# Grouped pairs of slots in a token-tower kernel: transposed scores ahead of plain scores, weighted sums three chunks at a time, and new slots for all tasks

## The chip, the cores and the metric

The kernel runs on one core of one Trainium2 chip. The metric is device time in microseconds (us), the median of several runs. The core has the engines PE (TensorE, matmuls; its weight loads are listed apart as PEld), DVE (VectorE), ACT (ScalarE), POOL (GpSimd) and SP (which only issues transfers here). They run their own instruction lists in order and meet at semaphores. PE writes only to PSUM, which has eight banks.

## What is computed

64 sequences of 128 tokens pass through an embedding, one differential-attention layer with a residual, and a routed expert layer with a residual. Cut to what matters here:

```python
turns_x = turns[x]                                     # gather, 8 numbers a token
emb = einsum(turns_x ** [0..4], poly) + pos            # then layernorm, gamma, beta
q1,k1,v1 = qkv(h, W_qkv1);  q2,k2,_ = qkv(h, W_qkv2)   # 12 heads of 16, h = layernorm(emb)
attn1 = softmax(q1 @ k1.T * scale);  attn2 = softmax(q2 @ k2.T * scale)
out = (attn1 - lam * attn2) @ v1                       # then RMS norm, projection, residual
top = argmax(h @ Wg + bg);  y = gelu(h @ W1[top] + b1[top]) @ W2[top] + b2[top]
```

## The kernel before

The 64 sequences are worked in 32 groups of two (GB = 2, 256 tokens). A software pipeline runs over **steps**, from -4 to 36; at one step each engine works on several groups at once, each at another stage. A step has twelve **slots**. The order inside a step is written out by hand: every engine has a plan (lines 50 to 64) that gives each named task a slot and an offset, the group it works on relative to the step. `"KO1": (2, -2)` is slot 2, for the group two steps behind. Each engine's list is unrolled in Python, slot by slot.

The attention of a group is twelve **chunks** of four heads. A chunk needs:

- **plain scores** (line 779), four matmuls with 48 contraction rows into one of two banks `s_bank`; DVE takes the maximum of each row (line 1165);
- the negated maxima, transposed on PE (`NM0`, `NM1`), copied out by ACT (`nmT0`, `nmT1`) and put by SP as row 49 under the queries in SBUF;
- **transposed scores** (line 785), four matmuls with 49 rows into the only bank `t_bank`; ACT takes the exponential into one of four buffers `probs` (line 926);
- the **weighted sum** (line 803) of `probs` with V (`Vx`) or with lambda times V (`Vl`, made by POOL in the task `VL`) into the only bank `o_bank`. Three chunks fill the bank; ACT copies it out (`o0` to `o3`), PE transposes it (`KO0` to `KO3`), and DVE scales by the reciprocal of the sums (`c0` to `c3`, `m0`, `m1`) and subtracts (`oo0`, `oo1`).

In each slot PE issues the plain scores of one chunk and the transposed scores of another, matmul by matmul in turn (they lie in different halves of the rows), then the weighted sum of a third, then the tasks of the slot. LAG_S, LAG_T and LAG_PV (line 46) say how many slots behind the group's start each of the three runs.

The other tasks on PE: `F1`, `F2` powers and embedding, `F3` the transposed activations, `F4a` to `F6b` the query and key projections, `Va`, `Vb` the values, `KT`, `KPa`, `KPb` the output projection, `KG`, `GL` the gate, `RK` the rank of a token in its expert's list. They share four banks `misc`; `BANK_OF` names each one's bank, and `claim` (line 646) makes a task wait until the last user of its bank has been read, by the semaphore in `READ_BY`. On DVE a slot is: reciprocals, the small norm and gate steps, then the maxima, then the larger element-wise work (`slot_step`, line 1169). POOL's tasks in a step, in order: `R3`, `SO`, `rms`, `X3L`, `scatter`, `XL`, `R1`, `gather`, `H0`, `VL`, `PW`, `R2`; `gather` and `scatter` are two indirect DMAs each.

After the last step a second loop runs over 35 tiles of 256 routed tokens (`expert_step`), bounded by its own matmuls. The change touches it only in which banks it uses.

## Time and profile before

| what | value |
|---|---|
| median of 3 runs | 1041.79 us (1040.57 to 1050.79) |
| the profiled execution, its own time | 1046.02 us |
| its span, first to last instruction | 1044.3 us |
| busy share of the span | PE 85%, DVE 71%, ACT 62%, POOL 57% |
| mean granted TensorE clock (1.00 is 2.4 GHz) | 0.927 |

The page's slices show three parts: a start of some 77 us in which the engines fill up one after another, a dense part to about 700 us in which one group leaves the pipeline in each step, and, after a drain, the expert tiles from 787 us to the end.

### The profile page before, as it was taken

The page shows a single profiled execution, that of the slowest core. Times are in us where ns is not written, and L with a number is a line of the kernel's source. Part 1 is how long each engine was busy: PE and PEld are TensorE (multiplying, and loading weights), DVE is VectorE, ACT ScalarE, POOL GpSimd, SP SyncE. Part 2 cuts the span into 40 slices and gives each one's busy share as a digit, 9 for nine tenths or more (in the row PEclk, how much of TensorE's full clock was granted, in tenths as well). Part 3 has the DMA queues.
Part 4 walks back from the last instruction along what each step waited for, and adds up shares of the span by engine and source line. Part 5 has one row for each costly group of instructions (what it writes and reads, how often), then busy time and mean ns, then how long its engine had stood idle before and what let it go on. Part 6 is the DMA issues. An engine that isn't in the chain of part 4 may idle for free.

```text
span 1044.3 us, 35413 instructions
## 1 busy us (share of the span) xinstructions
PE 890.7 (85%) x11931; PEld 617.0 (59%) x11932; DVE 743.9 (71%) x2085; ACT 652.1 (62%) x1409; POOL 595.9 (57%) x1055
## 2 busy tenths in 40 slices
PE   1669999989899999899899999986519999999995
PEld 0435566555565566556555666554317787887784
DVE  2456888887888788788888888865365666666663
ACT  0316778777787688678777887865535445444441
POOL 5553677787788677687778777532431233223322
PEclk9757999999999899899999999978558999999998
DMA  3373656656575557565667675546332222222220
GB/s 80 60 93 89 121 101 115 136 103 116 107 142 110 103 111 142 103 111 104 139 119 117 119 137 113 121 89 165 97 126 90 77 93 89 77 89 93 86 78 9
DMA packets 157317, 108.85 MB, mean 104 GB/s; under 512 B 17652, under 2 KB 146790, under 8 KB 157174
## 3 DMA queue, kind: packets, MB, share of 16 engines
q1 hardware_dynamic: 141554, 79.94, 40.2%
q0 software_dynamic: 9504, 19.68, 5.7%
q10 hardware_dynamic: 6116, 7.36, 2.5%
q8 instruction: 86, 1.41, 0.7%
q14 instruction: 57, 0.47, 0.2%
HBM read 59.91 MB, written 47.20 MB: 103 GB/s over the span
## 4 chain that ended last, share of the span: by engine, by line
PE 70%; DVE 11%; issue 7%; POOL 3%; DMA 3%; ACT 3%; ACTq 0%; SPq 0%; DVEq 0%; POOLq 0%
PE s_bank L779 10%; PE o_bank L803 9%; PE misc L708 7%; PE s_bank L844 6%; PE misc L672 6%; PE o_bank L856 5%; PE misc L856 5%; PE misc L664 5%; PE misc L724 4%; DVE nm L1165 4%; PE t_bank L844 3%; PE misc L844 3%; PE misc L694 2%; DVE bst L1134 2%; PE t_bank L785 2%
## 5 line engine op out<-in xcount | busy, mean ns | idle before, releaser
L926 ACT ACTIVATE probs<-t_bank 128x512 f32<-128x512 f32 x384 | 228.0, 594 | 129.3 <-PE t_bank L785 122.6
L1165 DVE TENSOR_REDUCE nm<-s_bank 128x4 f16<-128x512 f32 x384 | 260.4, 678 | 66.9 <-PE s_bank L779 62.9
L779 PE MATMUL s_bank<-Ks_all,Qs_all 48*128 48x128 f16 x1536 | 155.6, 224 | 48.0 <-DVE nm L1165 19.2
L626 POOL DMA_INDIRECT out_dram<-xn,tokens x70 | 72.8, 1040 | 188.2 <-DVE xn L1402 177.5
L785 PE MATMUL t_bank<-Qs_all,Ks_all 49*128 49x128 f16 x1536 | 165.6, 226 | 6.5 <-DMA Qs_all<-nmT 5.2
L779 PEld LDWEIGHTS s_bank<-Ks_all,Qs_all 48*128 48x128 f16 x1536 | 93.0, 96 | 116.8 <-issue 66.1
L708 PE MATMUL misc<-xT,wqkv 128*128 128x256 f16 x960 | 148.2, 291 | 8.9 <-DVE qkl L1283 6.3
L708 PEld LDWEIGHTS misc<-xT,wqkv 128*128 128x128 f16 x960 | 83.8, 102 | 54.6 <-issue 28.8
L785 PEld LDWEIGHTS t_bank<-Qs_all,Ks_all 49*128 49x128 f16 x1536 | 92.5, 96 | 9.3 <-DMA Qs_all<-nmT 5.4
L867 ACT ACTIVATE xT<-misc 128x768 f16<-128x768 f16 x50 | 40.6, 811 | 86.6 <-PE misc L664 62.1
L576 POOL DMA_INDIRECT turn<-in_L_tok_turns_dram,idx x64 | 65.1, 1017 | 34.6 <-POOL idx L571 24.9
L803 PE MATMUL o_bank<-probs,Vl 128*17 128x128 f32 x1536 | 82.8, 289 | 0.1
L803 PE MATMUL o_bank<-probs,Vx 128*17 128x128 f32 x1536 | 82.2, 287 | 0.0
L1384 DVE CAST Qs_all<-probs 128x512 f16<-128x512 f32 x105 | 46.6, 443 | 48.7 <-ACT probs L1037 48.6
L867 ACT ACTIVATE qkh<-misc 128x512 f16<-128x512 f32 x96 | 57.2, 595 | 32.5 <-PE misc L708 32.5
L552 POOL DMA_INDIRECT routed<-row,slot_i x64 | 65.8, 1028 | 20.1 <-issue 17.7
L1386 DVE TENSOR_TENSOR Qs_all<-probs,Qs_all 128x512 f16<-128x512 f32 x105 | 73.0, 695 | 3.6
L1283 DVE TENSOR_TENSOR qkl<-misc,qkh 128x512 f16<-128x512 f32 x96 | 65.2, 680 | 14.6 <-ACT qkh L867 14.5
L724 PE MATMUL misc<-ident,ot 128*128 128x128 f32 x384 | 68.9, 290 | 2.4 <-DVE o L1258 1.4
L867 ACT ACTIVATE oT<-misc 128x768 f16<-128x768 f16 x49 | 39.6, 808 | 43.7 <-PE misc L664 43.7
L867 ACT ACTIVATE ot<-o_bank 128x384 f32<-128x384 f32 x128 | 61.6, 481 | 3.0 <-PE o_bank L803 3.0
L856 PE MATMUL o_bank<-Ks_all,Qs_all 128*128 x648 | 57.9, 247 | 0.0
(192 smaller groups left out, 1984.8 us busy)
## 6 DMA issues: line engine op xcount, KB each, us to landing
Qs_all<-qk_dram SPq DMA_DIRECT2D x192, 96.0 KB
Ks_all<-qk_dram SPq DMA_DIRECT2D x192, 96.0 KB
row<-routed SPq DMA_DIRECT2D x35, 400.0 KB, 3.1
qk_dram<-qkh SPq DMA_DIRECT2D x32, 256.0 KB
qk_dram<-qkl SPq DMA_DIRECT2D x32, 256.0 KB
qk_dram<-qkh SPq DMA_DIRECT2D x32, 128.0 KB
qk_dram<-qkl SPq DMA_DIRECT2D x32, 128.0 KB
hb<-in_L_ffn_W_dram ACTq DMA_DIRECT2D x1, 2304.0 KB, 22.0
```

The costliest lines, as they stand in the source:

```text
L626: pool.indirect_dma_start(out=out.rearrange("b s d -> (b s) d"), out_offset=bass.IndirectOffsetOnAxis(ap=tokens[:, c, j:j + 1], axis=0), i ...
L708: mm = pe.matmul(m[:, half * GT:half * GT + GT], wqkv[:, r, part, t * P:t * P + P], xT[:, k, :], start=i == 0, stop=i == len(TERMS) - 1)
L724: mm = pe.transpose(m[:, c * P:c * P + P], ot[w % 2][:, c * P:c * P + P], ident[:, :])
L779: mm = pe.matmul(s_bank[k % 2][:, i * P:i * P + P], Qs[at.par(off)][rows, p, n], Ks[at.par(off)][rows, p, n], start=True, stop=True)
L785: mm = pe.matmul(t_bank[k_t % TBANKS][:, i * P:i * P + P], Ks[at.par(off_t)][rows, p, n], Qs[at.par(off_t)][rows, p, n], start=True, stop= ...
L803: mm = pe.matmul(o_bank[w % OBANKS][32 * j:32 * j + HD + 1, (cc % 3) * P:(cc % 3) * P + P], (Vx if w % 2 == 0 else Vl)[c][:, b, head, :], ...
L844: mm = pe.matmul(bank_[:, (t - 2 * k) * GT:(t - 2 * k + 1) * GT], w1f[:, bass.ds(at_w, P)], xe[at.par(0, 2)][:, ck, :], start=i == 0, stop ...
L856: mm = pe.matmul(y_bank[c][:, j * D:j * D + D], hid[:, c, x, k, j * P:j * P + P], w2f[:, bass.ds(e_down * (2 * HT * D) + (w * HT + k) * D, ...
L867: nc.scalar.activation(dst, src, ACT.Copy).then_inc(done, 1)
L926: nc.scalar.activation(probs[k % 4][:, :], t_bank[k % TBANKS][:, :], ACT.Exp, scale=SCALE)\
L1165: V.tensor_reduce(nm[at.par(off)][:, b, k % 2, 4 * (cc // 2):4 * (cc // 2) + 4], s_bank[k % 2][:, :].rearrange("n (i m) -> n i m", i=4), A ...
L1386: V.tensor_tensor(hid[:, c, 1, 2 * k:2 * k + 2, :], g, hid[:, c, 0, 2 * k:2 * k + 2, :], ALU.subtract).then_inc(S["hl_set"], 1)
```

## The change

Slots are taken in pairs on PE. A pair issues, in this order: the transposed scores of two chunks into two banks `t_bank` (eight matmuls), the plain scores of two chunks into the two banks `s_bank` (eight matmuls), `F2` if it falls here, the weighted sums of three chunks in one go where `PV_PLAN` says so (four times a step), and the tasks of both slots. The pair of transposed scores waits until both exponentials of the pair before are done; the pair of plain scores waits until both maxima of the pair before are done. `t_bank` becomes two banks, `misc` three; `probs` has six buffers. Every task gets a new slot and many a new bank; four of them (`NM0`, `RK`, `NM1`, `GL`) lie in the upper part of a bank behind another task (`BESIDE`), and readers wait until both writers are done (`both_there`). On DVE a pair is: maxima, small steps of the first slot, maxima, larger work of the first slot, then small steps and larger work of the second. `gather` moves from behind `R1` to before `X3L` and `XL` on POOL. PE's wait for DVE's set-up of the constants (line 762) moves to the first weighted sum.

```diff
-TBANKS, OBANKS = 1, 1
-LAG_S, LAG_T, LAG_PV = 6, 17, 19
+LAG_S, LAG_T = 6, 18
+PROBS = 6
-PE_PLAN = {"F5b": (0, 1), "F1": (0, 3), "NM0": (1, -1), "F6a": (1, 1), "RK": (1, -5), "F6b": (2, 1), "KO1": (2, -2),
-           "KT": (3, -3), "F2": (3, 3), "KO2": (5, -2), "KG": (5, -4), "KPa": (5, -3), "Va": (6, 1),
-           "KPb": (6, -3), "F3": (7, 2), "NM1": (8, -1), "Vb": (8, 1), "KO3": (9, -2), "GL": (9, -4), "F4a": (9, 2),
-           "F4b": (10, 2), "KO0": (10, -1), "F5a": (11, 2)}
+PV_PLAN = {0: (10, -1), 1: (0, -2), 2: (4, -2), 3: (6, -2)}
+PE_PLAN = {"F1": (0, 3), "NM0": (1, -1), "KO0": (1, -2), "KO1": (2, -2), "F6a": (2, 1), "F6b": (2, 1), "Va": (3, 1), "Vb": (3, 1),
+           "F2": (4, 3), "RK": (4, -5), "KT": (5, -3), "KO2": (6, -2), "KG": (6, -4), "F3": (7, 2), "NM1": (7, -1),
+           "KO3": (8, -2), "KPa": (8, -3), "KPb": (8, -3), "GL": (9, -4), "F4a": (9, 2), "F4b": (9, 2), "F5a": (10, 2),
+           "F5b": (11, 2)}
...
+ACT_PLAN = {"xT": (8, 2), "qkh0": (10, 2), "qkh1": (0, 1), "qkh2": (3, 1), "nmT0": (1, -1), "nmT1": (8, -1), "o0": (11, -1),
+            "o1": (1, -2), "o2": (5, -2), "o3": (7, -2), "powersT": (1, 3), "oT": (6, -3), "v": (5, 1),
+            "sq0": (9, -2), "sq1": (11, -2), "oh": (0, -3), "x3h": (3, -4), "gT": (7, -4), "xh0": (2, 2),
...
+DVE_PLAN = {"m0": (3, -2), "m1": (8, -2), "oo0": (5, -2), "oo1": (10, -2), "st1": (6, 3), "ag1": (7, 3),
+            "ag2": (11, 3), "ag3": (10, -3), "qkl0": (11, 2), "qkl1": (0, 1), "qkl2": (4, 1), "c0": (1, -2),
+            "c1": (3, -2), "c2": (7, -2), "c3": (8, -2), "E1": (5, 3), "E2": (7, 3), "st2": (10, 3), "h1": (9, -3),
+            "st3": (9, -3), "xn3": (2, -4), "g1": (10, -4), "g2": (0, -5), "g3": (1, -5), "r1": (5, -5),
...
-POOL_PLAN = {"SO": (1, -3), "VL": (9, 1), "rms": (1, -3), "scatter": (4, -5), "R2": (11, 3), "XL": (5, 2), "R1": (5, 3),
-             "gather": (7, 4), "R3": (0, -4), "H0": (8, 3), "PW": (9, 4), "X3L": (2, -4)}
+POOL_PLAN = {"SO": (1, -3), "VL": (0, 0), "rms": (1, -3), "scatter": (7, -5), "R2": (11, 3), "XL": (5, 2), "R1": (7, 3),
+             "gather": (2, 4), "R3": (10, -3), "H0": (8, 3), "PW": (10, 4), "X3L": (4, -4)}
...
-MISC = 4
-BANK_OF = {"F1": 1, "NM0": 3, "NM1": 3, "F6": 0, "RK": 1, "KT": 2, "KO1": 3, "F2": 1, "KO2": 2, "KG": 0, "KP": 3, "V": 1,
-           "F3": 0, "KO3": 2, "GL": 3, "F4": 0, "F5": 2, "KO0": 3}
+MISC = 3
+BANK_OF = {"F1": 2, "NM0": 2, "KO0": 1, "KO1": 2, "F6": 0, "V": 1, "RK": 2, "F2": 2, "KT": 0, "KO2": 1, "KG": 2, "NM1": 0,
+           "F3": 0, "KO3": 1, "KP": 2, "GL": 2, "F4": 1, "F5": 0}
+ASIDE = GB * D
+BESIDE = {"NM0": "F1", "RK": "F2", "NM1": "F3", "GL": "KP"}
...
+                for slot in range(0, SLOTS, 2):
+                    off, k = chunk_of(slot, LAG_T)
+                    if at.active(off):
...
+                        ge(pe, S["p_ready"], at.val(off, NCH, k))
+                        for i in range(4):
+                            for a in range(2):
+                                rows, p, n = head_of(k + a, i, HD * 3 + 1)
+                                mm = pe.matmul(t_bank[a][:, i * P:i * P + P], Ks[at.par(off)][rows, p, n],
+                                               Qs[at.par(off)][rows, p, n], start=True, stop=True)
...
                     off, k = chunk_of(slot, LAG_S)
...
+                        ge(pe, S["s_used"], at.val(off, NCH, k))
...
+                    if PE_PLAN["F2"][0] == slot:
+                        task(at, "F2")
+                    for w in range(4):
+                        if PV_PLAN[w][0] == slot and at.active(PV_PLAN[w][1]):
+                            weighted(at, w, PV_PLAN[w][1])
                     for name in PE_TASKS:
-                        if PE_PLAN[name][0] == slot:
+                        if slot <= PE_PLAN[name][0] < slot + 2 and name != "F2":
                             task(at, name)
...
-                for slot in range(SLOTS):
-                    slot_step(at, slot)
+                for slot in range(0, SLOTS, 2):
+                    maxima(at, slot)
+                    begin(at, slot)
+                    maxima(at, slot + 1)
+                    finish(at, slot)
+                    begin(at, slot + 1)
+                    finish(at, slot + 1)
```

## Rows read from the trace of the kernel before

**Rows 1.** Windows by part: us, PE, PEld, DVE, ACT, POOL busy, clock, DMA share, GB/s.
```profile
77.40:136.50 59.10, 55.56 (x745) 34.63 (x745) 44.61 (x110) 39.99 (x89) 31.98 (x64) 0.86 0.48 100
136.50:653.20 516.70, 474.93 (x7354) 308.21 (x7345) 431.94 (x1321) 405.94 (x901) 397.23 (x743) 0.98 0.63 118
653.20:786.90 133.70, 84.04 (x1181) 52.77 (x1173) 77.88 (x239) 74.83 (x147) 49.51 (x74) 0.73 0.47 124
```

**Rows 2.** Windows of line 717 alone (two a step): us, PE, PEld, clock, DMA, GB/s.
```profile
136.50:653.20 516.70, 11.32 (x51) 4.67 (x50) 0.98 0.63 118
```

**Rows 3.** Windows, two single steps, the second one disturbed.
```profile
301.66:321.52 19.86, 18.71 (x302) 12.30 (x294) 17.23 (x55) 16.23 (x37) 16.32 (x31) 1.00 0.70 125
321.52:346.07 24.55, 21.27 (x303) 13.16 (x294) 18.24 (x55) 16.49 (x37) 17.01 (x33) 0.87 0.51 103
```

**Rows 4.** Waits, 136.5 to 653.2 us, of PE and PEld: total us, times, longest.
```profile
PE s_bank L779 <- issue: 11.2, 9, 2.4
...
PEld s_bank L779 <- issue: 49.8, 185, 2.6
PEld s_bank L779 <- DVE nm L1165: 29.9, 66, 1.4
```

**Rows 5.** Chain of work, 235 to 246 us, a weighted sum at half the clock.
```profile
237.57 0.56 PE o_bank L803 x8
```

**Rows 6.** Chain of work, 296 to 340 us: start us, length to the next piece, what.
```profile
303.86 0.65 PE misc L708 x5
...
308.58 0.48 PE misc L724 x3
309.06 0.33 PE misc L664 x6
309.39 0.41 PE misc L672 x5
...
311.57 0.16 PE s_bank L779
311.90 0.34 PE o_bank L803 x8
312.24 0.44 PE misc L664 x6
...
325.82 0.76 PE misc L694 x4
```

**Rows 7.** Waits of POOL in the step from 301.66 to 321.52 us.
```profile
POOL turn L576 <- POOL idx L571: 0.8, 1, 0.8
POOL os L507 <- ACT os L867: 0.7, 1, 0.7
POOL routed L552 <- issue: 0.5, 2, 0.3
```

**Rows 8.** Groups by line, 136.5 to 653.2 us: count, busy us, mean ns, idle before.
```profile
L926 ACT ACTIVATE probs<-t_bank 128x512 f32<-128x512 f32 x301 | 178.6, 593 | 86.4 <-PE t_bank L785 83.1 <-issue 0.3
...
L1324 DVE SCALAR_TENSOR_TENSOR e<-emb,mv,gamma 128x192 f32<-128x192 f32 x50 | 18.4, 409 | 0.0
...
L1258 DVE TENSOR_TENSOR o<-misc,rc 128x192 f32<-128x192 f32 x50 | 17.1, 342 | 0.0
```

**Rows 9.** Chain of work, 296 to 340 us, pieces on DVE.
```profile
298.40 0.60 DVE nm L1165
299.00 0.53 DVE bst L1134 x2
...
301.75 0.61 DVE qkl L1283
```

**Rows 10.** Timeline of POOL in the start: start us, us, what, idle before.
```profile
32.94 0.19 POOL L571 COPY idx<-ids 128x2 int32<-128x2 int32 x1
...
35.77 0.83 POOL L590 TENSOR_TENSOR e<-e,rs 128x384 f32<-128x384 f32 x1
...
44.98 0.43 POOL L507 TENSOR_TENSOR xs<-xn,xs 128x128 f16<-128x128 f32 x1 [3.85 <-ACT xs L995]
```

More of the change, by code:

```diff
@@ new lines, in step @@
+                        for i in range(4):
+                            for a in range(2):
+                                rows, p, n = head_of(k + a, i, HD * 3)
+                                mm = pe.matmul(s_bank[a][:, i * P:i * P + P], Qs[at.par(off)][rows, p, n],
+                                               Ks[at.par(off)][rows, p, n], start=True, stop=True)
+                                if i == 3:
+                                    mm.then_inc(S["s_ready"], 1)
+                    if PE_PLAN["F2"][0] == slot:
+                        task(at, "F2")
@@ L1246, in slot_step, with finish, due @@
                                   token_no[:, bass.ds(at.val(off, GB, 0), GB)].unsqueeze(2)).then_inc(S["id_set"], 1)
-                maxima(at, slot)
+            def finish(at, slot):
+                def due(name):
+                    return DVE_PLAN[name][0] == slot and at.active(DVE_PLAN[name][1])
                 for w in range(4):
```

153 lines of the change are left out of this document (75 added, 78 removed), and 5 rows, old and new, of the table DVE_PLAN.

## The prediction

> **What bounds the kernel now.** I read the page first, then the busy windows by part, then single steps, then the waits and the chain inside a step.
>
> The page's three parts are worth different things. The expert tiles after 787 us keep their instructions, so the change has to act before that. The windows [rows 1] give the dense part: from 136.5 to 653.2 us PE is busy 475 of 517 us, DVE 432, ACT 406, POOL 397. Line 717, the transpose of the maxima, runs twice a step; 51 of them in that window, with one at each edge, make 25 steps [rows 2]. So a step takes 516.7 / 25 = 20.67 us, and one microsecond a step is worth 25 us of the kernel.
>
> Not all steps are alike [rows 3]. An undisturbed one takes 19.86 us with PE busy 18.7. A disturbed one takes 24.55 us at a mean clock of 0.87: PE stops for up to 2.4 us with nothing to wait for in the profile (the "issue" row [rows 4]), and then runs for a while at half the clock, 1.2 GHz, where a weighted sum takes 0.56 instead of 0.34 us [rows 5, 6]. The excess over 19.86 is 0.81 us a step in the mean, 20 us in all.
>
> Inside an undisturbed step the chain of work runs almost entirely through PE [rows 6]: it is the pacer. Behind it stand DVE with 17.2 us busy, ACT with 16.2, and POOL with 16.3 [rows 3]. POOL's number misleads. Of its 3.5 idle us in that step, 0.8 is a wait for its own copy of the indices, 0.5 the issue of the two scatters [rows 7], and most of the rest gaps between its own dependent instructions. Only 0.7 us is a wait worth naming for another engine (ACT's copy `oh`). **POOL therefore needs about 19.86 - 0.7 = 19.1 us for its list**, just below today's step. This decides the forecast.
>
> **What the change takes from PE.** Two moments in the rows give the price of a change of kind on PE. Four score pairs are issued about 0.055 us apart (0.16 for three distances), 0.22 us in all, but the weighted sum starts 311.90 - 311.57 = 0.33 us after the first of them: 0.11 us is lost. Six transposes of line 664 take 0.33 us when the next matmuls are of the same kind, and 0.44 us when they are not [rows 6]: 0.11 again. In the waits the same thing is the 185 short stops of PEld for "issue" [rows 4]. Today a slot has three such changes (tasks to scores, scores to weighted sum, weighted sum to tasks); less the places where one falls away, some 33 a step. After the change there are 6 into the scores, 5 out of them (`F2` follows without one), one out of `F2`, and 4 out of the weighted sums: 16. Removed: 17 x 0.11 = 1.8 us a step.
>
> The lengths of the new pairs follow. Scores cost 0.22 + 0.22 + 0.11 = 0.55; three weighted chunks 3 x 0.23 + 0.11 = 0.80; `KO` 0.38 to 0.48, `F3`, `KG`, `KT` 0.33 (0.44 at a change), `V` and `KP` halves 0.41, projections 0.55 (0.65 at a change), `F2` 0.64 (0.76 with the change) [rows 6]; the small ones (`F1`, `GL`, `NM`, `RK`) I put at 0.2 to 0.3, below the six transposes' 0.33. That gives, for slots 0, 2, 4, 6, 8 and 10: 2.35, 2.96, 2.57, 2.60, 3.26 and 2.55, in sum 16.3 us of PE work. The 29.9 us that PE's loads spend behind the maxima, 1.2 us a step [rows 4], would be free to go too.
>
> **New waits.** Both maxima now stand near the head of DVE's pair, and the work that frees PE's banks behind them. I walk one step, counting 0.07 us for a handover. An exponential occupies ACT for 0.59 us, 0.49 where the next one overlaps it by 0.1 [rows 8]; a maximum costs DVE 0.60 us, a `qkl` 0.61, a pair of statistics 0.53 [rows 9], `E2` 0.65 for its two, a product 0.27 to 0.34 [rows 8].
>
> - Slot 2: the transposed scores wait for the second exponential of the pair before. It ends 0.46 (issue and length of the scores) + 0.49 + 0.90 (`qkh1`, `oh`) + 0.60 + 0.07 = 2.52 after that pair's start, 0.17 later than PE's own 2.35. The plain scores wait 0.3 more, since DVE ends slot 11 late.
> - Slot 4: `F2` takes over the bank that `m0` reads, the last work of DVE's pair before: 0.35. `KT` waits for `qkl2`: 0.66 + 1.20 + 0.68 + 0.07 = 2.61 after the pair's start against 2.49: 0.12.
> - Slot 8: `KO3` waits for `c2` (0.4), and `F4a` for `m1`. From the plain scores of slot 6 DVE has to do four maxima (2.4), `r2`, `st1`, `c2`, `ag1`, `E2`, `c3` (2.4) and `m1` (0.34): 5.2, so `F4a` can't start before 0.66 + 5.2 + 0.07 = 5.9 after the start of slot 6, and it and `F4b` add 1.2. PE alone would be through at 5.86; the pairs 6 and 8 take 7.1.
>
> The round comes to 2.52 + 3.2 + 3.0 + 7.1 + 2.55 = **18.4 us**, with DVE almost never idle (17.2 of it is work). So PE and DVE together would give 1.5 us a step, and POOL's 19.1 stands in the way: behind it `XL` becomes late for `F3`, and `PW` for `F1`.
>
> **What moves without a price.** ACT has 16.2 us of work in 19. `VL` gets two steps of slack. On SP the transfers of `nmT` and the twelve of the query and key stacks keep their order; the first `nmT` row must be in SBUF at slot 6 and is issued after slot 1, some 5 us earlier. Copies, statistics and products keep their shapes. The set-up wait moved off PE frees little, as DVE still does the set-up before its maxima.
>
> **The start.** In the first steps POOL's chain is `R1`, `gather`, `H0`: from the copy at 32.94 to 35.77 us, 2.8 us, the gather lies between the norm and `H0`. It moves in front of `XL`, where POOL waits anyway, up to 3.85 us [rows 10]. Three such steps: 8.4 us. Against it, `V` now stands ahead of `F2`: 2 x 0.41 us, twice that at half the clock, once or twice. Net 6 us, at worst 0.
>
> **The sum.** POOL's 19.1 plus 0.2, since in the walk its inputs from the end of DVE's pairs (`mv3`, `mv2`) come only 0.5 to 0.8 us ahead: 19.3. Of the disturbances I keep half, 0.4 (a PE stop of 2.4 us is covered up to the 0.5 to 1.8 us by which POOL lags): 19.7. Dense part: 25 x (20.67 - 19.7) = 24 us. The seven or so steps at its two ends, where POOL is not full (32 of 59 us [rows 1]), gain perhaps 0.7 each: 5. Start: 6. In all 35. The profiled execution takes 1046.0, 4.2 above the median of the runs, so 1011 in its terms and **1007 us** against the median of 1041.8.
>
> **The rivals.** Within 1% (10.4 us) is about what a measurement of this kernel can't tell from no change.
>
> *POOL's waits are not all its own.* If the 0.8 behind the indices and the issue gaps fall away in the new order, the round of 18.4 decides; with 0.4 of disturbances 25 x 1.87 = 47, and with the ends and the start 985 us. Against it: the 0.8 stands in the undisturbed step too [rows 7].
>
> *POOL passes everything on.* A pacer with no reserve keeps the whole 0.8 of disturbances, and 19.5 + 0.8 = 20.3 leaves 9 us: 1033, no measurable change if the start brings nothing. The bounds of POOL's place are 18.4 and this.
>
> *The handovers (the other side).* The round passes some 14 times between PE, ACT and DVE, where today PE has work queued in between. I count 0.07 us; PE's stops before scores are 0.27 us in the mean (49.8 / 185 [rows 4]). If each handover costs that, the round is 18.4 + 14 x 0.2 = 21.2 and, with half the disturbances, 21.6: 25 x 0.9 = 23 us slower, 1065. It decides from a round of 20.7 on, a handover of 0.23 us.
>
> *The clock.* PE will wait more than now. In the stretch 653 to 787 us, where it is busy 63%, the mean granted clock is 0.73; in the dense part at 92% it is 0.98 [rows 1]. I expect about 85%. If a quarter of PE's 16.3 us ran at half the clock, at 1.65 times the price [rows 5, 6], a step would grow by some 2.6 us: 22.3, and 1080 us. Against it: the undisturbed step has its stops too and still shows 1.00 [rows 3]. The Trainium skill (TensorE: Matmul & The Clock Gate, "A second HAM failure mode: psum-queue depth-cycling") says that small idle times between groups of matmuls can make the clock swing between its two levels. By that rule this rival would win; the dense part before doesn't show it.
>
> **How the numbers follow.** POOL paces, 19.3 to 20.0 a step: 0.53, 992 to 1024 us. The round of 18.4 decides: 0.12, about 985. No measurable change: 0.20. Handovers: 0.10. Clock: 0.05. Faster by over 1%: 0.53 + 0.12 = 0.65; within: 0.20; slower: 0.15. The range 984 to 1045 leaves out the two slower rivals and the fast half of the one at 985.
>
> **What would show it.** Right: line 717 comes twice in 19.2 to 20.0 us; PE's loads stop for "issue" before scores some 100 times instead of 185; POOL's waits in a step are its own, and PE waits for POOL (`xs` at line 664 or `powers` at 688), which it doesn't now in the dense part. Wrong: PE waits for the exponentials in every pair, DVE idles over 2 us a step (handovers), or the dense clock falls below 0.95. If POOL shows a step below 19 us, its floor was misread.

## The result, and the profile after

The changed kernel takes **984.12 us** in the median (982.56 to 986.18), the kernel before 1041.18 beside it: a ratio of 0.9445, 95% interval 0.937 to 0.952. It is faster by 57 us, where 35 were forecast (1007 us). Its profiled execution took 983.0 us, with a span of 980.9; that of before took 1046.0, with a span of 1044.3, and lies 4.8 above the median of this comparison, so the two spans are 63.4 us apart. (Ratios here and below leave out executions that were slow as a whole, so they needn't be the quotient of the medians.)

Windows of the changed kernel, cut where those of before are, at the first `NM0`, at that of the fourth group and at that of the 29th; then one step (us, PE, PEld, DVE, ACT, POOL busy, clock, DMA share, GB/s):

```profile
61.86:122.97 61.11, 46.47 (x715) 34.14 (x714) 47.17 (x128) 37.67 (x87) 34.05 (x68) 0.89 0.58 101
122.97:601.02 478.05, 422.64 (x7347) 327.70 (x7346) 441.41 (x1319) 394.55 (x900) 386.68 (x742) 1.00 0.65 127
601.02:730.00 128.98, 73.93 (x1244) 56.90 (x1236) 81.04 (x250) 77.35 (x158) 50.12 (x76) 0.80 0.49 130
...
333.56:352.74 19.18, 16.95 (x295) 13.10 (x295) 17.74 (x54) 15.68 (x37) 15.64 (x32) 1.00 0.68 129
```

The 25 dense steps take 478.05 us instead of 516.7 [rows 1]: 19.12 us a step instead of 20.67, 38.65 us in all. The fourth group's `NM0` comes at 122.97 instead of 136.5 (13.5 us), and from the 29th group's to the end it is 379.9 instead of 391.1 (11.2). Together 63.4. TensorE was busy 18.7 of 19.86 us in an undisturbed step [rows 3], and is now busy 16.95 of 19.18; DVE has become the fullest engine. Not one step of the 25 is disturbed any more: the longest takes 19.5 us.

Waits of the changed kernel in the dense part (total us, times, longest):

```profile
ACT probs L950 <- PE t_bank L790: 76.7, 106, 2.2
DVE nm L1196 <- PE s_bank L803: 30.2, 71, 0.6
POOL routed L563 <- DVE slot_i L1312: 22.5, 22, 3.0
POOL turn L587 <- POOL idx L582: 19.8, 24, 0.8
...
PEld t_bank L790 <- issue: 14.9, 81, 0.2
PE misc L727 <- DVE o L1294: 13.8, 25, 0.6
PE misc L707 <- DVE hit L1249: 13.5, 19, 0.9
PE misc L683 <- POOL xs L519: 10.5, 22, 0.5
...
PE misc L683 <- DVE qkl L1319: 7.2, 21, 0.5
```

PEld's short stops ahead of scores fell from 185 [rows 4] to 81. TensorE now waits in four places of each step (`F4a` line 727, `F1` 707, `F3` and `KT` 683), POOL 0.9 us for the slot numbers. The timeline of one step shows how these hang together (start us, us, engine, line, idle time and its releaser):

```profile
333.25 0.38 PE L707 MATMUL misc<-ident,powers 128*40 128x128 f32 x2 [0.85 <-DVE hit L1249]
...
341.46 0.93 DVE L1269 COPY row<-token_no 128x2 int32<-128x2 int32 x1
...
341.94 0.42 POOL L517 TENSOR_TENSOR xs<-xn,xs 128x128 f16<-128x128 f32 x1
...
342.91 0.14 DVE L1312 TENSOR_REDUCE slot_i<-where 128x2 int32<-128x8 f32 x1
...
343.13 0.38 PE L683 MATMUL misc<-ident,xs 128*128 128x128 f16 x4 [0.51 <-POOL xs L519]
...
343.88 1.01 POOL L563 DMA_INDIRECT routed<-row,slot_i  x1 [0.90 <-DVE slot_i L1312]
...
350.09 0.15 DVE L1299 TENSOR_TENSOR hit<-misc,top 128x8 f32<-128x8 f32 x1
...
352.00 0.22 POOL L621 TENSOR_TENSOR powers<-powers 128x16 f32<-128x16 f32 x1
...
352.43 0.38 PE L707 MATMUL misc<-ident,powers 128*40 128x128 f32 x2 [0.65 <-DVE hit L1249]
```

Three rings can be read out of this, loops of work in which each engine waits for another and which close on themselves. The first goes over `PW`: from `F1` to the end of `slot_i` 9.79 us in the median of the dense steps, to the scatter 0.83, POOL's work from the scatter to the end of `PW` 8.35, to the next `F1` 0.22: 19.19. (The profile names line 1249, `hit`, as the releaser of `F1`. But the count of `hit` that `F1` waits for is that of line 1299, reached at 350.24; `powers` ended 0.21 us before `F1`.) The second runs over two steps: `F3` to the next step's `slot_i` 19.11, scatter 0.83, POOL's list from there to the end of `XL` 18.29, `F3` 0.14, in sum 2 x 19.19. Hops around any ring add up to the period, so such a sum alone proves nothing: a ring sets the step only if none of its hops has slack.

The hop from `F1` to `slot_i` has slack in it. DVE's copy of two numbers per row (line 1269) stands ahead of `slot_i`; the program puts no wait before it, and yet it takes 0.93 us in the step shown, and 0.10 in the kernel before. It ends when an operation of POOL ends: in 21 of the 24 copies of the dense part 0.03 to 0.04 us after the first half of `XL` (line 517, above from 341.94 to 342.36), however early it began. That makes the third ring, of POOL and DVE alone: from the end of that half of `XL` to the end of the copy 0.04 us, to the end of `slot_i` 0.66 (in every step), to the scatter 0.82, POOL's list from there to the end of the same half of the next `XL` 17.67: 19.19. In it each hop is as long in almost every step, and TensorE has no part. The experiments test the three.

### The profile page after: what moved, and what is told of

It reads as the page before. It is cut to its first block, busy times and chain, and to the rows that moved or that the text cites. A ratio compares the mean times of both kernels' runs of the same rounds, so it can differ in the third digit from the quotient of the medians.

```text
span 980.9 us, 35167 instructions
## 1 busy us (share of the span) xinstructions
PE 808.5 (82%) x11931; PEld 633.5 (65%) x11932; DVE 754.5 (77%) x2085; ACT 637.2 (65%) x1409; POOL 586.3 (60%) x1055
## 4 chain that ended last, share of the span: by engine, by line
PE 44%; POOL 18%; DVE 13%; issue 12%; DMA 5%; ACT 3%; SPq 3%; ACTq 0%; POOLq 0%; DVEq 0%
PE s_bank L868 6%; PE t_bank L868 6%; PE o_bank L880 5%; PE misc L880 5%; PE misc L727 5%; DMA Qs_all<-nmT 4%; DVE nm L1196 3%; PE misc L683 3%; PE misc L691 3%; PE t_bank L790 3%; DVE qkl L1319 2%; PE misc L743 2%; POOL routed L563 2%; PE s_bank L803 2%; POOL turn L587 2%
## 5 line engine op out<-in xcount | busy, mean ns | idle before, releaser
L1196 DVE TENSOR_REDUCE nm<-s_bank 128x4 f16<-128x512 f32 x384 | 254.1, 679 | 52.2 <-PE s_bank L803 51.9
L727 PE MATMUL misc<-xT,wqkv 128*128 128x256 f16 x960 | 128.5, 284 | 21.5 <-DVE o L1294 16.4
L727 PEld LDWEIGHTS misc<-xT,wqkv 128*128 128x128 f16 x960 | 91.9, 101 | 44.8 <-DVE o L1294 19.2
L790 PE MATMUL t_bank<-Qs_all,Ks_all 49*128 49x128 f16 x1536 | 77.7, 221 | 27.2 <-DMA Qs_all<-nmT 19.9
L803 PE MATMUL s_bank<-Ks_all,Qs_all 48*128 48x128 f16 x1536 | 77.1, 219 | 10.0 <-DVE nm L1196 9.9
L790 PEld LDWEIGHTS t_bank<-Qs_all,Ks_all 49*128 49x128 f16 x1536 | 44.2, 95 | 58.7 <-DMA Qs_all<-nmT 25.4
L743 PE MATMUL misc<-ident,ot 128*128 128x128 f32 x384 | 72.1, 298 | 3.5 <-DVE o L1285 2.6
L891 ACT ACTIVATE oT<-misc 128x768 f16<-128x768 f16 x49 | 39.6, 807 | 43.0 <-PE misc L683 43.0
L803 PEld LDWEIGHTS s_bank<-Ks_all,Qs_all 48*128 48x128 f16 x1536 | 51.9, 95 | 13.2 <-DVE nm L1196 12.1
L830 PE MATMUL o_bank<-probs,Vl 128*17 128x128 f32 x1536 | 56.3, 281 | 0.3 <-issue 0.3
L1064 ACT ACTIVATE probs<-s_bank,b1T 128x256 f32<-128x256 f32 x106 | 44.4, 470 | 17.3 <-PE s_bank L868 16.7
```

What stands on the lines that cost most here:

```text
L727: mm = pe.matmul(m[:, half * GT:half * GT + GT], wqkv[:, r, part, t * P:t * P + P], xT[:, k, :], start=i == 0, stop=i == len(TERMS) - 1)
L743: mm = pe.transpose(m[:, c * P:c * P + P], ot[w % 2][:, c * P:c * P + P], ident[:, :])
L790: mm = pe.matmul(t_bank[a][:, i * P:i * P + P], Ks[at.par(off)][rows, p, n], Qs[at.par(off)][rows, p, n], start=True, stop=True)
L803: mm = pe.matmul(s_bank[a][:, i * P:i * P + P], Qs[at.par(off)][rows, p, n], Ks[at.par(off)][rows, p, n], start=True, stop=True)
L891: nc.scalar.activation(dst, src, ACT.Copy).then_inc(done, 1)
L1196: V.tensor_reduce(nm[at.par(off)][:, b, k % 2, 4 * (cc // 2):4 * (cc // 2) + 4], s_bank[k % 2][:, :].rearrange("n (i m) -> n i m", i=4), A ...
```

## Experiments

Two questions: what were the disturbances that the change took away, and what sets a step before and after. The table has the medians of the runs; the other columns come from the trace of each kernel: the fourth group's `NM0`, and mean and median length of the 25 dense steps, all in us. Names in b_ start from the kernel before, names in a_ from the changed one.

| kernel | median us | ratio to before | 4th group at | step, mean | step, median |
|---|---|---|---|---|---|
| before | 1041.2 | 1 | 136.5 | 20.67 | 20.09 |
| after | 984.1 | 0.945 | 123.0 | 19.12 | 19.19 |
| b_nm_first | 1110.3 | 1.060 | 147.3 | 22.43 | 22.49 |
| b_nm1_early | 1049.5 | 1.009 | 139.9 | 20.65 | 20.49 |
| a_nm1_late | 995.8 | 0.956 | 122.4 | 19.56 | 19.42 |
| b_gather2 | 1063.1 | 1.021 | 125.7 | 21.84 | 21.57 |
| a_gather7 | 1117.5 | 1.075 | 139.6 | 23.75 | 23.93 |
| b_pool_plus | 1046.4 | 1.007 | 148.6 | 20.61 | 20.36 |
| b_pe_plus | 1065.3 | 1.023 | 144.0 | 21.00 | 20.67 |
| a_pool_plus | 1025.6 | 0.988 | 123.7 | 20.59 | 20.76 |
| a_pe_plus | 993.4 | 0.958 | 122.0 | 19.49 | 19.29 |
| a_id_early | 980.6 | 0.945 | 124.1 | 18.86 | 18.69 |
| a_pw6 | 996.4 | 0.958 | 124.1 | 19.52 | 19.22 |
| a_pw6_id | 995.7 | 0.956 | 122.5 | 19.51 | 19.23 |
| a_pw7 | 991.1 | 0.950 | 127.6 | 19.11 | 19.26 |
| a_plain_first | 966.7 | 0.930 | 120.3 | 18.57 | 18.46 |
| a_plain_id | 968.7 | 0.935 | 119.9 | 18.66 | 18.46 |
| a_best4 | 978.8 | 0.938 | 124.1 | 18.82 | 18.55 |

### The disturbances of before

All six gaps of TensorE over 0.9 us in before's dense part (193.75, 235.69, 278.43, 340.13, 425.11 and 508.91 us) stand at the start of slot 11. There the transposed scores of the seventh chunk (number 6 from zero) first need the second tile's row of maxima in the 49th row of the stacks, which SyncE brings by the two DMAs from `nmT`. Timeline of before at one of them, SyncE's issues and then TensorE:

```profile
414.42 3.96 SPq L407 DMA_DIRECT2D Qs_all<-qk_dram  x6
420.30 1.55 SPq L416 DMA_DIRECT2D Qs_all<-nmT  x2
...
425.11 0.26 PE L779 MATMUL s_bank<-Ks_all,Qs_all 48*128 48x128 f16 x1 [2.12 <-issue]
425.12 0.29 PE L785 MATMUL t_bank<-Qs_all,Ks_all 49*128 49x128 f16 x1
```

The first instruction after the gap is a plain score, so the profile puts the stop to "issue". But the kernel before waits for the transposed scores' operands at the head of the group, and their row was issued 4.8 us earlier.

**b_nm_first** brings the row forward in SyncE's order:

```diff
+                neg_max(at, 1, v_nm[1])
+                if at.active(1):
                     apart(sp, S["t_ready"], v_t)
...
                     stack(c, 0, (0, 0, 1))
-                neg_max(at, 1, v_nm[1])
-                if at.active(1):
```

> The kernel before, with one change on SyncE: the DMAs that bring the second tile's row of maxima to the 49th row of the stacks are issued ahead of the wait for the transposed scores and of the stack DMAs, not behind them. Theory A (the stalls of the kernel before at the start of slot 11 are transposed scores that wait for that row): the six gaps of TensorE of 1.0 to 2.4 us in the dense part vanish, the granted clock there is 1.00, a step takes 19.8 to 20.0 us where it took 20.67 on average; 25 steps x 0.7 to 0.9, so 17 to 22 us off: 1019 to 1025 us. Theory B (TensorE stops there by itself, as I assumed in the prediction): the gaps stay, and the time is that of before within 3 us.

It is 6% slower, which neither theory had. Waits of this kernel, dense part:

```profile
PE s_bank L779 <- DMA Qs_all<-nmT: 48.2, 23, 3.6
```

The stall has moved from slot 11 to slot 5 (305 to 380 us has it at 308.99, 330.56, 353.60 and 378.72) and comes in nearly every step. SyncE now waits for the second row before it may issue the stacks; in the step around 345 us the stacks went out from 340.86 to 348.4, and the next step's *first* row, ready at 346.75, only behind them at 348.45. So theory A holds for the place (the row behind SyncE's stacks makes the stall, and the stall follows the row), and its number was wrong: moving one row in a full queue makes the other late.

**b_nm1_early** leaves the queue alone and makes the row itself earlier:

```diff
-"NM1": (8, -1)
+"NM1": (7, -1)
...
-"nmT1": (8, -1)
+"nmT1": (7, -1)
```

> The kernel before, with the transposing of the second tile's maxima (NM1) and its ACT copy in slot 7 where they were in slot 8: the 49th row can leave one slot (some 1.65 us) earlier, and SyncE's order is as before. Theory A (the stalls at the start of slot 11 are transposed scores that wait for this row, whose DMA starts when NM1's copy is done): the gaps of 1.0 to 2.4 us on TensorE in the dense part fall under 0.7 us, the half clock behind them goes, the mean step falls from 20.7 to 19.9 to 20.1: 15 to 20 us off, 1020 to 1026 us. Theory B (TensorE stops there by itself): nothing changes, 1040 within 3 us. Theory C (the maxima of the last chunk are not there in slot 7): a new wait of NM1 for DVE of 0.3 to 0.6 us in each step, which takes back 8 to 15 us.

Theory A came. The steps of 23.6 to 24.6 us are gone (the longest has 21.8), TensorE's stops for "issue" fell from 11.2 to 0.5 us in all, and the dense clock rose from 0.98 [rows 1] to 1.00. Waits, window and part of one step of this kernel:

```profile
PE misc L717 <- DVE row L1309: 20.4, 25, 1.2
...
PE s_bank L779 <- issue: 0.5, 2, 0.3
```

```profile
139.89:656.03 516.14, 464.34 (x7353) 306.21 (x7345) 429.95 (x1320) 406.14 (x901) 393.40 (x741) 1.00 0.62 118
```

```profile
335.74 0.73 DVE L1309 SCALAR_TENSOR_TENSOR row<-misc,rms,hb 128x192 f32<-128x192 f32 x2
...
336.52 0.23 PE L717 MATMUL misc<-ident,nm 128*24 128x128 f16 x1 [0.80 <-DVE row L1309]
```

The 20.4 us are a price like the one that theory C named, but not for its reason. `NM1` in slot 7 waits 0.8 us in each step, and not for the last maxima, which were done 3.8 us before (at 332.72): it shares bank 3 with `KP`, and waits until DVE's `h1` (line 1309) has read that bank. This takes back all that the stalls had cost: 516.14 us, as before.

**a_nm1_late** asks the changed kernel the same thing the other way round. The change has `NM1` one slot earlier and `LAG_T` one larger, five slots between them instead of three; this run makes it three again:

```diff
-"NM1": (7, -1)
+"NM1": (9, -1)
...
-"nmT1": (8, -1)
+"nmT1": (9, -1)
```

> The changed kernel, with NM1 and its ACT copy in slot 9 where they were in slots 7 and 8, so that from NM1 to the transposed scores that read the 49th row there are three slots as in the kernel before, and not five. Theory A (the stalls of before were this row coming too late, and the change took them away by its two slots of margin): TensorE's gaps of 1 to 2.5 us in front of the transposed scores of slot 0 come back in part or all of the steps, the mean step rises from 19.12 to 19.8 to 21 us: 1000 to 1030 us. Theory B (the stalls had another cause): no gap over 1 us in the dense part, 984 within 4 us.

995.81 us, 12 more: between theory B (984 within 4) and the low end of theory A (1000). Five gaps of 0.9 to 1.8 us stand in front of the first transposed scores again, where the changed kernel has one of 0.94. Timeline of this kernel at two of them:

```profile
236.38 0.28 PE L790 MATMUL t_bank<-Qs_all,Ks_all 49*128 49x128 f16 x4 [1.19 <-DMA Qs_all<-nmT]
...
472.26 0.34 PE L790 MATMUL t_bank<-Qs_all,Ks_all 49*128 49x128 f16 x6 [1.81 <-DMA Qs_all<-nmT]
```

Now the releaser has its right name, as the transposed scores come first. Only a part of the 12 us is theirs: `F4a` also waits longer, 0.68 us, and the median step rose by 0.23. All three runs agree on the cause: a row that arrives when it is needed, with nothing to spare.

### Where the gather stands

**b_gather2** and **a_gather7** change one number, in opposite directions:

```diff
-"gather": (7, 4)
+"gather": (2, 4)
```

(a_gather7 has the two lines the other way round.)

> The kernel before, with the gather of the embeddings in slot 2 where it was in slot 7: one edit of the planned places. Theory A (the start of the program hangs on POOL's list, so a gather ahead of the other POOL work of a step shortens each of the first steps): the first maxima after the set-up come 6 to 10 us earlier than at 77.47 us, the dense steps stay at 20.7, 6 to 12 us off: 1029 to 1035 us. Theory B (the start gain came from TensorE's order and the banks): no change, 1041 within 3 us.

> The changed kernel, with the gather back in slot 7, between the first and the second norm's work of POOL. Theory A (as for the same edit of the kernel before): the start is 8 to 12 us longer, the dense step the same (19.1 to 19.2 us): 992 to 996 us. Theory B (the start gain came from the rest): 984 within 3 us.

The start behaves as theory A has it: the first `NM0` comes at 67.95 instead of 80.14 us in b_gather2 and the fourth group's 10.8 us earlier, and both come some 16 us later in a_gather7. That the dense steps stay the same was wrong in both. b_gather2 loses 1.2 us a step, since the 3.4 us of the gather now stand ahead of `X3L` and `KG` waits for it (28.3 us over the dense part, below). a_gather7 loses 4.6. Waits in the dense part, first of b_gather2, then of a_gather7:

```profile
PE misc L664 <- POOL row L509: 28.3, 24, 1.7
```

```profile
POOL routed L563 <- DVE slot_i L1312: 72.0, 24, 3.0
POOL row L517 <- ACT row L891: 44.9, 24, 2.4
...
PE misc L707 <- POOL powers L621: 94.4, 24, 5.3
```

POOL's list in a_gather7 is as long as in the changed kernel; only 3.4 us of it moved from ahead of the scatter to between the scatter and `PW`. POOL is idle for 5 us a step and TensorE waits for it all the same. The copy of the two numbers lies beside no POOL operation here and takes 0.15 us, so the third ring is open, and the ring over `PW` sets the step. It reads 11.21 + 0.84 + 11.67 + 0.21 = 23.93: POOL's hop grew by 3.3, and that of TensorE and DVE by 1.4, as the long stops bring the half clock (0.87 in the mean). So the place, not the length, sets the step.

### One microsecond more, on POOL and on TensorE

**b_pool_plus** and **a_pool_plus** add one operation per step behind H0:

```diff
+                    pool.tensor_tensor(e2[:, :, :], h0[:, :, :], mid(bproj[:, :], GB), ALU.add)
```

**b_pe_plus** and **a_pe_plus** run the first half of `F5` and of `F6` twice:

```diff
+                    again = 2 if half == 0 and name[1] in "56" else 1
-                    for i, (k, r, part) in enumerate(TERMS):
+                    for i, (k, r, part) in list(enumerate(TERMS)) * again:
```

> The kernel before, with one more POOL operation of 1.0 us in each step (the sum with the bias behind H0 a second time, into a scratch tile), nothing else. Theory A (TensorE and DVE pace the step of before, POOL waits 0.7 us for the low halves of the normed values, and TensorE comes to POOL's results 1.0 to 1.7 us after they are there): most falls into those slacks, 0 to 0.3 us a step, 1040 to 1048 us. Theory B (the prediction's: POOL's list of 19.1 us is the pacer): 0.8 to 1.0 us a step, 1060 to 1067 us.

> The kernel before, with ten of its projection matmuls in each step (the first halves of F5 and F6) run twice into the same place: by the rows of five and ten such matmuls (0.72 and 1.27 us) 1.1 us more on TensorE in each step, nothing else changed. Theory A (TensorE is what paces the step of before, 19.0 busy of 19.9 us, and POOL waits for it): the whole 1.1 us shows in each step, 25 x 1.1 = 27 us and some more at start and end: 1065 to 1075 us. Theory B (POOL's list of 19.1 us paces it, as the prediction had it, and TensorE stops for its own reasons): a part of it falls into TensorE's stops, 0.3 to 0.6 us a step, 1048 to 1056 us.

In before, POOL's extra microsecond disappears from the sum: the dense part takes 515.18 instead of 516.70 us [rows 1], and POOL's wait for the low halves falls from 39.6 to 20.0 us (waits of before; then window and waits of b_pool_plus):

```profile
POOL os L507 <- ACT os L867: 39.6, 25, 5.2
...
POOL rs L489 <- DVE mv L1139: 5.5, 25, 0.5
...
POOL xs L507 <- ACT xs L995: 5.0, 18, 2.1
```

```profile
148.56:663.74 515.18, 475.83 (x7351) 305.99 (x7345) 438.93 (x1321) 405.88 (x901) 419.71 (x765) 0.99 0.63 118
```

```profile
POOL os L507 <- ACT os L868: 20.0, 25, 4.3
```

Theory A; POOL's list didn't pace before. (The median step grew by 0.27 us; the disturbed steps lost as much.) It paces the start: the fourth group comes 12 us later. TensorE's extra work (busy 495.2 instead of 474.9 in the dense part, 0.8 a step) lengthens the median step by 0.6 and the mean by 0.33: the wait for `qkl`, 5.1 us before, is gone, and part of the stalls too. That lies between the two theories; TensorE paces before, with DVE in its waits.

> The changed kernel, with the same extra POOL operation of 1.0 us behind H0, between the scatter and PW. Theory A (loop of two steps: F3, TensorE and DVE 19.2 us to the slot numbers, 0.8 to the scatter, POOL 18.3 us to XL, F3: only one of its two steps is POOL's): 0.5 us a step, 994 to 1000 us. Theory B (loop of one step: F1, 9.8 us to the slot numbers, scatter, POOL 8.35 us to PW, F1): 1.0 us a step, 1008 to 1014 us. Theory C (POOL's list alone, with 0.9 us of idle time at the scatter): 0.1 us a step, 984 to 989 us.

> The changed kernel, with the ten extra matmuls of F5 and F6 (0.8 to 0.95 us more TensorE time a step, as measured in the kernel before). Theory A (loop of two steps, one of them TensorE's): 0.4 to 0.5 us a step, 993 to 999 us. Theory B (loop of one step, in which only the five matmuls of F6 lie): 0.4 to 0.5 as well, this run does not part the two. Theory C (POOL paces it): under 0.15 us a step, 984 to 989 us. Theory D (TensorE paces it): the whole 0.8 to 0.95, 1004 to 1010 us.

In the changed kernel it is the other way round. With POOL's extra operation the steps that keep the full clock take 20.1 to 20.3 us, a full microsecond more. That is theory B, the ring over `PW`, but as well the ring of POOL and DVE (0.03 + 0.66 + 0.83 + 18.73 = 20.25): this run doesn't part the two. With `F1` waiting up to 1.8 us the clock falls to 0.95 and the mean of the steps goes to 20.59, so the time lies beyond all three theories.

With TensorE's (0.96 us a step) the time, 993.4 us, is the low end of theories A and B, and the mean step grows by 0.37. But the steps are of two kinds: 13 take 19.2 to 19.4 us, hardly more than without the extra work, and 11 take 19.6 to 20.1. In ten of these eleven, and in no other, DVE comes so late that its copy ends only behind the second half of `XL`. So TensorE's work doesn't lengthen the step by half of itself, as the two rings over TensorE would have it; it decides behind which of POOL's operations the copy ends. Waits of a_pool_plus and window of a_pe_plus, dense part:

```profile
PE misc L708 <- POOL powers L622: 29.8, 19, 1.8
```

```profile
122.04:609.35 487.31, 446.57 (x7597) 352.69 (x7596) 437.21 (x1318) 392.09 (x900) 386.90 (x741) 1.00 0.61 125
```

### The copy of the token numbers

**a_id_early** moves a copy of two numbers per row:

```diff
                 if due("r1"):
...
                                         AX.X, ALU.add).then_inc(S["taken_set"], 1)
-                if due("r2"):
-
-                    off = DVE_PLAN["r2"][1]
                     V.tensor_copy(row[at.par(off)][:, :, IDW:IDW + 1].bitcast(I32),
```

> The changed kernel, with the copy of the two token numbers per row moved from slot 6 to the end of slot 5's bookkeeping on DVE, a place where POOL is in its gather DMAs. Theory A (the copy takes 787 ns because it runs beside POOL's two-input operations, and the loop of two steps from the scatter over TensorE and DVE back to the scatter has it in it): the copy falls to 0.1 to 0.2 us, the slot numbers come 0.6 to 0.8 us earlier, a step takes 0.3 to 0.4 us less (18.8): 25 to 29 steps, so 8 to 11 us off: 973 to 976 us. Theory B (POOL's list alone, 18.3 us and what it waits for its own ends, sets the step): POOL waits less at the scatter but the step stays at 19.1: 984 within 3 us. Theory C (the copy is long because of what it follows on DVE, not of POOL): it stays at 0.8 us at its new place and nothing changes.

The median step falls to 18.69, by 0.5, and POOL waits for `slot_i` only 3 times (22 before): its list, 18.52 from the scatter to the end of `XL` and 0.17 to the next scatter, now sets the step. The whole gains 3.5 us, little more than the runs spread, and not the 8 to 11 of theory A, since a few steps stay longer (in two of them, of 20.4 us, the copy takes 2.0) and the start and the end are 1.1 us longer each. The copy in before, in the changed kernel and here (durations min/median/max in ns):

```profile
L1245 DVE COPY row<-token_no x32: 96/105/244, 159.8 to 772.0; 128x2 int32<-128x2 int32 x32
```

```profile
L1269 DVE COPY row<-token_no x32: 155/828/947, 149.4 to 709.0; 128x2 int32<-128x2 int32 x32
```

```profile
L1266 DVE COPY row<-token_no x32: 153/158/2000, 149.2 to 703.1; 128x2 int32<-128x2 int32 x32
```

Same shape, same engine: 0.83 us where POOL runs `X3L` and `XL`, 0.16 where POOL waits for its gather. It isn't slow work: its end hangs on POOL's operations, whose four halves these are. The longest copies run through all of them, as one of a_best4 does (below); in before it lies inside POOL's square root (line 491) and takes 0.10 us, so not every POOL operation holds it:

```profile
355.90 1.99 DVE L1269 COPY row<-token_no 128x2 int32<-128x2 int32 x1
...
357.19 0.66 POOL L519 TENSOR_TENSOR xs<-xn,xs 128x256 f16<-128x256 f32 x1
```

```profile
369.82 0.69 POOL L491 TENSOR_TENSOR rms<-rms,mhalf 128x2 f32<-128x2 f32 x1
369.87 0.10 DVE L1245 COPY row<-token_no 128x2 int32<-128x2 int32 x1
```

The Trainium skill (SBUF — State Buffer, "Who interferes with whom") says that a DVE copy can enter a mode that takes the port pair it shares with GpSimd, and that whichever comes second then waits for the whole instruction of the other. The rows beside `X3L` and `XL` agree, those beside the square root don't show it; which mode this copy runs in, no run shows. Nor does any run leave the copy in its place and lift the hold: that POOL holds it is read from the rows, and a_id_early, which moves it, is the nearest experiment.

### Where PW stands

**a_pw6** puts `PW` ahead of the scatter, **a_pw6_id** adds the early copy, **a_pw7** puts `PW` right behind the scatter and `R1`:

```diff
-"PW": (10, 4)
+"PW": (6, 4)
```

(in a_pw7 the new place is (7, 4))

> The changed kernel, with POOL's powers of the turns (PW, 0.85 us) in slot 6, ahead of the scatter, where they were in slot 10, behind the scatter and both norms' work. Theory A (a loop over two steps sets the step: scatter, the rest of POOL's list, XL, F3 on TensorE, TensorE and DVE to the next slot numbers, scatter; and F1 waits for PW): PW goes into the 0.9 us in which POOL waits for the slot numbers, F1 waits no more (0.65 to 0.89 us a step), so a step falls from 19.18 to 18.3 to 18.6: 15 to 22 us off, 962 to 969 us. Theory B (POOL's list by its sum sets the step): the list is as long as before, 19.1 us stay, 984 within 3 us. Theory C (TensorE and DVE by themselves set it): F1 loses its wait but another takes its place; 984 within 3 us.

> The changed kernel with both moves, PW in slot 6 and the copy of the token numbers one slot earlier on DVE. Theory A (loop over two steps): both add up, a step of 17.9 to 18.2 us, close to DVE's busy time of 17.7 us a step: 25 steps x 1.0 to 1.3, 952 to 960 us. Theory B (either alone already reaches the next bound, 18.7 us): as the better of the two alone, 975 to 980 us.

> The changed kernel, with PW in slot 7: behind the scatter and the first norm's square root, ahead of the 3.8 us of H0 and R3, behind which it was. With PW in slot 6 POOL waited up to 1.8 us for the gathered turns themselves; here they have 2.3 us more. Theory A (the step is the loop F1, TensorE and DVE to the slot numbers 9.8 us, scatter 0.8, POOL to PW 8.35, F1 0.2: 19.2 in all): F1 waits no more, the loop is 3.8 us shorter and binds no longer, and POOL's list without waits, 18.3 to 18.4 us, takes over: 25 steps x 0.8, 962 to 967 us. Theory B (POOL's list and the work of TensorE and DVE set 19.1 us by themselves): 984 within 3 us.

None gains. In a_pw6 `PW` comes before its data: POOL, in the middle of its list, waits for the gathered turns (row below), single steps reach 22 us, and the early copy makes no difference to that. a_pw7 avoids it: `F1` no longer waits, `PW` is there 3.9 us ahead of it, and the step is 19.11 as it was. Waits in the dense part, of a_pw6 and of a_pw7:

```profile
POOL powers L617 <- DMA turn<-in_L_tok_turns_dram,idx: 18.1, 15, 1.8
```

```profile
POOL routed L563 <- DVE slot_i L1312: 22.3, 23, 2.5
...
PE misc L683 <- POOL xs L519: 10.6, 23, 0.5
```

Theory B's number, but not its reason: POOL still waits for `slot_i` 22.3 us, so its list isn't the bound. The ring over two steps (`F3`, `slot_i`, scatter, `XL`) could be, 19.17 + 0.83 + 18.35 + 0.15 = 2 x 19.25, but the 0.5 us that `F3` waits for `XL` reach nobody: `F4a` behind it waits 0.57 us for DVE all the same, and DVE doesn't stop in between. The ring of POOL and DVE stands unchanged: 23 of 24 copies end behind the first half of `XL`, and 0.03 + 0.66 + 0.82 + 17.73 = 19.24. `PW` isn't in it, so moving `PW` gives nothing. Each of its hops is as short here as in the runs with other steps, so the step can't be shorter while the copy ends there. How short a step TensorE and DVE would reach by themselves no run shows.

### The order inside a pair

**a_plain_first** puts the block of plain scores ahead of the block of transposed ones, the only part of the change that its name puts first, undone:

```diff
-                    off, k = chunk_of(slot, LAG_T)
...
-                                mm = pe.matmul(t_bank[a][:, i * P:i * P + P], Ks[at.par(off)][rows, p, n],
...
                                 mm = pe.matmul(s_bank[a][:, i * P:i * P + P], Qs[at.par(off)][rows, p, n],
...
+                    off, k = chunk_of(slot, LAG_T)
...
+                                mm = pe.matmul(t_bank[a][:, i * P:i * P + P], Ks[at.par(off)][rows, p, n],
```

> The changed kernel with the plain scores ahead of the transposed scores in each pair of slots, all else as it is: the order of the change undone. Theory A (the order matters little, the grouping and the places carry the gain): step 19.1 to 19.3 us, 984 within 5 us. Theory B (with the transposed scores behind, each of them comes a group of 8 matmuls, some 0.5 us, later at ACT, and ACT's exponentials and the weighted sums come later with them; they have their own lag and no one waits): same. Theory C (plain scores first wait for DVE's maxima of the pair before, since both banks must be free at once): DVE's waits move to TensorE in front of each pair, 6 pairs x 0.1 to 0.3 us, a step of 19.8 to 21 us: 1000 to 1030 us.

966.67 us (964.88 to 968.34): 17 us *faster* than the changed kernel, which no theory had. Waits in the dense part and one step of it:

```profile
DVE nm L1196 <- PE s_bank L790: 14.1, 50, 0.7
...
POOL routed L563 <- DVE slot_i L1312: 6.7, 4, 2.3
```

```profile
324.00:342.50 18.50, 16.64 (x290) 12.93 (x290) 17.54 (x54) 15.33 (x36) 15.67 (x31) 1.00 0.74 133
```

DVE takes its tasks in order and the maxima stand at the head of each pair. With the plain scores first it waits 14.1 us for them and not 30.2, and comes earlier to the copy, which now ends behind the first half of `X3L` (19 of 24 copies) and not of `XL`: 0.39 us in the median. So `slot_i` is there before POOL is through with `XL`. POOL now hardly waits for it, and 18.46 us is the length of POOL's own list, the floor of this arrangement.

**a_plain_id** joins this with the early copy, **a_best4** adds `PW` in slot 7 and POOL's copy of the indices ahead of the square root before it:

```diff
...
+                        apart(pool, turns_in[c], at.turned(off - 3, 32) if at.active(off - 3) else 0)
+                        pool.tensor_copy(idx[:, c, :], ids[:, bass.ds(at.val(off, GB, 0), GB)]).then_inc(S["idx_set"], 1)
                 if due("rms"):
```

> The changed kernel with plain scores ahead of transposed ones and the copy of the token numbers in DVE's slot 5, the two edits that each made it faster (18.5 and 18.7 us a step). Theory A (they shorten the same leg, TensorE and DVE to the slot numbers, and add up until POOL's 18.3 us bind): 18.2 to 18.3 us a step, 958 to 963 us. Theory B (plain scores first already took POOL out of its two-input operations' way, so nothing is left of the copy): 18.5 us, 967 within 3 us.

> The changed kernel with four moves: plain scores ahead of the transposed ones in each pair, PW in slot 7, the copy of the token numbers in DVE's slot 5, and POOL's copy of the gather's indices ahead of the square root of the norm in front of it, so that the 0.83 us that POOL waits for this copy lie beside other work. Theory A (with the loop over PW open POOL's list is the bound, and the last move takes 0.8 us out of it): a step of 17.7 to 18.2 us, near DVE's busy time of 17.2 to 17.7: 940 to 955 us. Theory B (TensorE and DVE cannot go under 18.3 with their handovers): 958 to 965 us.

a_plain_id stays at 18.46 us a step: POOL's list binds, so an earlier `slot_i` has nothing left to give. a_best4 shortens the list, and the median step is 18.55 all the same. Its window:

```profile
124.12:594.61 470.49, 425.65 (x7347) 327.76 (x7346) 450.39 (x1318) 395.05 (x901) 388.29 (x740) 1.00 0.66 130
```

DVE is busy 450.4 us there with as many instructions as took 438.5 in a_plain_first. Two of them are longer: the copy (23.8 us in the dense part, 10.7 before) and the subtraction `oo` (26.8, 21.8 before); no other changed by more than 1 us. The steps alternate between 18.5 us, with a copy of 0.16, and 19.4, with a copy of 2.0 that ends behind the last half of `XL`. So moving POOL's list has put the copy beside POOL's operations again. What holds the shorter steps at 18.5 no run takes apart. a_plain_first remains the fastest of all.

## Why the prediction was right or wrong

**Faster, by a POOL-bound step near 19.3: right in sign and nearly in the step, for a wrong reason.** The undisturbed step is 19.18 us.

**What TensorE saves: right.** 1.8 us a step were forecast; in an undisturbed step TensorE's busy time fell from 18.71 [rows 3] to 16.95, by 1.8. (In the mean it fell by 2.1 a step, from 474.93 [rows 1] to 422.64 in all, since in before some of it ran at half the clock.)

**The new waits: right in place.** `F4a` behind `m1` (0.57 us in every step), `KT`, `F3` behind `XL` and `F1` behind `PW` are all there. The handovers stayed small (the 81 short stops before scores are 0.18 us in the mean, where that rival counted 0.27), so that rival is out. The clock rival is out too: no stop in the dense part reaches a microsecond, and none brings the half clock there. What long stops do shows a_gather7: 94 us of waits for `powers`, a clock of 0.87. The rule that the prediction cited from the Trainium skill (TensorE: Matmul & The Clock Gate, "A second HAM failure mode: psum-queue depth-cycling") finds no case here: four short waits a step leave the clock at 1.00.

**"POOL therefore needs about 19.1 us for its list": wrong.** I took all of POOL's short gaps for its own. It needs 18.46, where it waits for hardly anyone (a_plain_first); part of the rest were waits for DVE and ACT, 0.2 us a step each (5.5 and 5.0 us over the dense part of before), and in the changed kernel 0.9 us for `slot_i`. In before it didn't pace (b_pool_plus). What sets the changed step is a ring of POOL and DVE, closed by the copy whose end hangs on `XL`; it comes to 19.19 and so, by luck, close to my 19.3: a list read 0.6 us too long, and a copy's 0.7 left out. The walk went through TensorE, ACT and DVE and then put POOL's list beside it, and never asked what POOL's own operations do to DVE's.

**"Of the disturbances I keep half": the step that failed.** I read "issue" [rows 4] as TensorE stopping with nothing to wait for, and charged half of the 0.81 us a step to the changed kernel. They were waits for the second tile's row. On SyncE I looked at the first row alone ("some 5 us earlier"); the second one has `NM1` in slot 7 where it was in 8 and its use one slot later, and with these two slots no step is disturbed. The mean step is 19.12 where 19.7 was forecast: 0.4 of the 0.58 is this, 10 us of the kernel, the rest the 0.1 of the undisturbed step and the shorter first and last of the 25 (18.1 and 17.9). Of the 28 us by which the forecast fell short of the 63 in the profiled executions, 14.6 lie in the dense steps, 7.5 in the start and 6.2 at the end.

**Start: the right mechanism, mis-sized.** 6 us forecast, 13.5 measured. The gather alone gives 10.8 of before's start (b_gather2); I counted 2.8 a step over three steps and took off `V` against it, which doesn't show.

**End: mis-sized.** 5 forecast, 11.2 measured. It isn't in the expert tiles, which take 235.4 us from the first output to the last in both kernels; the last `slot_i` comes 108.2 us after the 29th group's `NM0` instead of 119.0. No run took these last steps apart; a_gather7 has nearly the same end as the changed kernel, 382.4 us against 379.9, so most of it isn't the gather's.

**"Copies ... keep their shapes": not their price.** This is the term that I put at nothing. `r2`'s copy went from 0.10 to 0.83 us, and POOL waits behind it: the step is 0.73 above POOL's list, 18 us of the kernel. a_id_early, which moves the copy, takes 0.5 of it off, a_plain_first all of it.

**The order inside the pair** got no price of its own. It costs 17 us of what the rest of the change brings, by way of that copy. The rival at 985 us had the number, but its mechanism (a round of 18.4 with disturbances of 0.4) isn't what happened.

## What to carry to other kernels

Before a stop is booked as having no cause, look at all operands of the group behind it: where the first instruction of a group carries the wait of a later one, the profile names the wrong releaser or none, and a stop that always stands at the same place of a step has a cause. An engine's floor isn't its span less the waits with a name; add a microsecond to it and see. In a loop over in-order engines, follow the ring through every queue and back to its start, and then ask of each hop whether it has slack: the hops of any loop add up to the period, so only the ring in which none can shrink sets it. What counts is the work between two handovers, so moving an operation within its list can cost more than its own length (a_gather7). And compare each small instruction's length with that of the same shape elsewhere: one that waits for no semaphore and is longer is a wait that the profile doesn't name.

## What was unexpected of the hardware

A DVE copy of 128 x 2 numbers takes 0.10 us in before, 0.83 in the median beside POOL's two-input subtractions, up to 2.0 where it runs through four of them, and 0.16 when moved away from them; it ends 0.03 to 0.04 us after one of them ends. POOL's square root, in before, doesn't hold it. One such copy a step, 0.7 us longer than alone, set the pace of the whole pipeline. An engine with 5 us of idle time in a 24 us step (POOL in a_gather7) can still be what the others wait for.
